# A cross-attention and mixture-of-experts kernel: the feed-forward's second product transposed, and the last batch's attention output turned by DMA

**Profiler page.** The page is one execution under the profiler, slowest core; times in us unless marked ns, Lnnn a source line. Parts: engine busy times, 40 slices in busy tenths (PEclk is TensorE's granted clock), DMA queues, the critical chain, the costliest instruction groups (busy, mean ns, idle before and its releaser), DMA issues.

```text
span 1533.4 us, 35984 instructions
## 1 busy us (share of the span) xinstructions
PE 1479.2 (96%) x15036; PEld 1120.3 (73%) x15036; DVE 1185.1 (77%) x2635; ACT 997.8 (65%) x1426; POOL 990.8 (65%) x507
## 2 busy tenths in 40 slices
PE   6899999999999999999999999999999999999978
PEld 5577777775668888786567887788566778877745
DVE  5888888846888888864788888884678888887255
ACT  5678888864157788875317888776514877787421
POOL 1589999961058988993008899997102899888400
PEclk9999999999999999999999999999999999999989
DMA  8122232211012222221002222221100122220000
GB/s 274 70 68 75 86 95 63 82 26 46 1 51 64 74 59 59 66 63 59 1 1 71 59 69 61 84 63 30 58 1 25 59 84 65 73 59 14 13 1 13
DMA packets 85235, 87.46 MB, mean 57 GB/s; under 512 B 58704, under 2 KB 76336, under 8 KB 85072
## 3 DMA queue, kind: packets, MB, share of 16 engines
q1 hardware_dynamic: 79504, 79.65, 17.5%
q10 hardware_dynamic: 5568, 5.51, 1.3%
HBM read 70.46 MB, written 1.84 MB: 47 GB/s over the span
## 4 chain that ended last, share of the span: by engine, by line
PE 86%; POOL 4%; DVE 3%; ACT 3%; issue 1%; DMA 1%; SPq 1%; DVEq 0%; ACTq 0%
PE o_ps L1119 28%; PE sc_ps L1096 25%; PE sc_ps L1035 17%; PE a_ps L1070 8%; PE a_ps L1035 4%; POOL p_hl L465 3%; ACT p_f L568 1%; DMA w<-in_wo 1%; PE o_ps L1070 1%; DVE sc_ps L851 1%; PE a_ps L1074 1%; POOL keys L454 1%; POOL keys L458 1%; DVE xn L794 1%; ACT p_hl L563 1%
## 5 line engine op out<-in xcount | busy, mean ns | idle before, releaser
L465 POOL TENSOR_TENSOR p_hl<-p_f,p_hl 125x896 f16<-125x896 f32 x384 | 720.0, 1895 | 366.9 <-ACT p_f L568 366.8
L1119 PEld LDWEIGHTS o_ps<-keys,p_hl 125*128 125x128 f16 x9216 | 532.4, 98 | 72.1 <-POOL p_hl L465 0.6
L1119 PE MATMUL o_ps<-keys,p_hl 125*128 125x129 f16 (+3 forms) x9216 | 562.0, 213 | 0.5 <-POOL p_hl L465 0.5
L1096 PE MATMUL sc_ps<-q_all,keys 128*125 128x448 f16 x2304 | 531.1, 355 | 7.6 <-ACT p_f L568 7.6
L851 DVE SCALAR_TENSOR_TENSOR sc_ps<-sc_ps,mask_c,shift_b 125x896 f32<-125x896 f32 x384 | 444.4, 1158 | 75.5 <-PE sc_ps L1096 64.5
L563 ACT ACTIVATE p_hl<-sc_ps 125x896 f16<-125x896 f32 x384 | 352.3, 917 | 194.9 <-DVE sc_ps L851 190.2
L794 DVE CUSTOM_DVE_ANT_0 xn<-a_ps,mask_b 128x500 f32<-128x500 f32 x609 | 396.2, 673 | 37.7 <-PE a_ps L1070 34.5
L1096 PEld LDWEIGHTS sc_ps<-q_all,keys 128*125 128x125 f16 x2304 | 297.2, 137 | 114.4 <-ACT p_f L568 12.1
L568 ACT ACTIVATE p_f<-sc_ps 125x896 f32<-125x896 f32 x384 | 351.3, 915 | 13.6 <-POOL p_hl L465 13.5
L1070 PE MATMUL a_ps<-keys,q_all 128*128 128x500 f16 x609 | 222.7, 374 | 12.1 <-ACT keys L520 6.6
L690 ACT ACTIVATE p_f<-sc_ps 128x448 f32<-128x448 f32 x56 | 30.5, 544 | 182.4 <-PE sc_ps L1035 182.4
(11 more groups left out here) (136 smaller groups left out, 1247.8 us busy)
## 6 DMA issues: line engine op xcount, KB each, us to landing
ct_f<-in_ctxT SPq DMA_DIRECT2D x32, 750.0 KB, 4.2
c_f<-in_ctx SPq DMA_DIRECT2D x32, 750.0 KB
mask_u<-in_maskT SPq DMA_DIRECT2D x32, 187.5 KB
q_all<-in_wqT SPq DMA_DIRECT2D x4, 512.0 KB, 8.4
w<-in_wo SPq DMA_DIRECT2D x2, 1024.0 KB, 14.0
p_f<-in_x ACTq DMA_DIRECT2D x4, 448.0 KB, 3.6
xg<-in_x ACTq DMA_DIRECT2D x4, 448.0 KB, 3.6
out<-xg ACTq DMA_DIRECT2D x4, 448.0 KB, 3.2
```

The lines of the kernel that those rows point to most:

```text
L465: nc.gpsimd.tensor_tensor(p_hl[0:SP, k % NPB, 1, :], p_f[0:SP, k % 2, :], p_hl[0:SP, k % NPB, 0, :], ALU.subtract).then_inc(p_ready, 1)
L1096: mm = nc.tensor.matmul(sc_ps[k % 2][0:SP, a, 0:HALF], ct[u][kp][:, keys_k], q_all[:, b % GB, qp, a * HALF:(a + 1) * HALF], start=n_pass = ...
L1119: mm = nc.tensor.matmul(o_ps[:, bank, at:at + c1 - c0], p[:, t * 128:(t + 1) * 128], cv[u][0:SP, k, c + c0:c + c1], start=k == 0 and t in ...
```

**Starting point.**

| what | value |
|---|---|
| time, median of 3 runs (lowest to highest) | 1536.88 us (1536.01 to 1536.98) |
| the profiled execution: its time; its span | 1535.23 us; 1533.4 us |
| TensorE matmul busy, granted clock over the span | 1479.2 us (96%), 0.995 |
| VectorE, ScalarE, GpSimd busy | 1185.1 us (77%), 997.8 us (65%), 990.8 us (65%) |
| chain of work that ended last: share of TensorE, GpSimd, VectorE, ScalarE | 86%, 4%, 3%, 3% |
| window 784 to 788 us (a feed-forward): TensorE busy, VectorE busy | 4.00 us, 3.46 us |
| VectorE's reduction of a segment of 500 scores (L794), mean | 0.673 us |
| TensorE idle until VectorE's output update (L1001), over the span | 1.9 us |
| ScalarE's copy that makes the high part of a batch's output (L553), median | 0.952 us |

**Reference program.**

```python
q = layernorm(x) @ Wq; k = ctx @ Wk; v = ctx @ Wv          # k, v repeated for 16 heads
attn = softmax(where(mask, q @ k.T / sqrt(128), -inf))
x = x + tanh(g_xattn) * ((attn @ v) @ Wo)
X = layernorm(x)
s = sigmoid(X @ gate_w.T); idx = top_k(s + router_bias, 2); w = s[idx] / sum(s[idx])
y = sum_e w_e * (silu(X @ W1[e]) * (X @ W3[e])) @ W2[e]    # 8 experts, width 176
shared = (silu(X @ sw1.T) * (X @ sw3.T)) @ sw2.T           # width 352
x = x + tanh(g_ffn) * (y + shared)
```

**Modification.**

`down` has the weights as the stationary operand and the hidden values as the moving one: six matmuls of 448 columns for each hidden tile, where there were twelve of 256, and the result has the model width on the partitions. The residual and the store follow in that layout (`x2t`, loaded from a transposed copy of x that the host lays out; the output is turned back on the host), beside the old `xg`, which still feeds the layer norm. The eighth batch's output is turned by DMA as the others', after ScalarE's and GpSimd's split, and the projection takes the eighth batch later. The weights' pieces move from chunks 8 to 11 to chunks 7 to 10.

```diff
-PART_SLOTS = [(i, k) for i in range(1, GB - 1) for k in range(8, NC)]
+PART_SLOTS = [(i, k) for i in range(1, GB - 1) for k in range(7, NC - 1)]
-PROJ_SUM, PROJ_OUT, PROJ_BACK, NEXT_X_AT = 2, 6, 11, 6
+PROJ_SUM, PROJ_BACK, NEXT_X_AT = 2, 10, 6
+        x2t = stage[:, 0:KD * GT].rearrange("p (k n) -> p k n", k=KD)
 # SyncE
-                if b >= 3 and (b - 3) % GB < GB - 1:
+                if b >= 3 and b % GB != 2:
                     out_back(b - 3)
+                if b >= 3 and b % GB == 1:
+                    out_back(b - 2)
 # GpSimd, the group's end
                 run(g)
+                o_lo(g * GB + GB - 1)
                 if has_next:
                     first_keys(g * GB + GB)
 # ScalarE, the group's end (load_residual for later groups: in the first batch, chunk 3)
                 normalise(b_last)
-                for j in range(N_O):
-                    out_turn(j, (g + 1) * GROUP_TURNS - N_O + j + 1, j)
+                split_o(b_last)
+                if g == 0:
+                    act.wait_ge(w_ready, N_PARTS)
+                    load_residual(0)
                 if has_next:
                     load_next(g + 1)
...
+            def load_residual(g):
+                act.dma_start(x2t[:, :, :], xT[:, bass.ds(g * GT, GT)].rearrange("(k p) n -> p k n", k=KD)
+                              ).then_inc(x_in, 16)
 # VectorE
-                for j in range(N_O):
-                    out_turn(g, j, j)
...
-                dve.wait_ge(x_in, g * 16 + 16)
+                dve.wait_ge(x_in, g * 32 + 32)
+                for k in range(KD):
+                    dve.wait_ge(proj_copied, g * KD + k + 1)
+                    nc.vector.scalar_tensor_tensor(x2t[:, k, :], proj_t[:, k, :], gates[:, 0:1], x2t[:, k, :],
+                                                   ALU.mult, ALU.add)
...
-                for t in range(NT):
-                    acc = a_ps[0:TT, t // 2, (t % 2) * D:(t % 2 + 1) * D]
-                    nc.vector.scalar_tensor_tensor(xg[0:TT, t, :], acc, gates[0:TT, 1:2], xg[0:TT, t, :],
+                for k in range(KD):
+                    nc.vector.scalar_tensor_tensor(x2t[:, k, :], a_ps[:, k, 0:GT], gates[:, 1:2], x2t[:, k, :],
                                                    ALU.mult, ALU.add).then_inc(y_ready, 1)
 # TensorE
-                project(0, range(PROJ_SUM, PROJ_OUT), slice(0, GB - 1))
-                for j in range(N_O):
-                    take("out", j, g, GB, 0, 0, next_turn0 - N_O, j + 1)
-                project(0, range(PROJ_OUT, PROJ_BACK), slice(0, GB - 1))
-                pe.wait_ge(a_used, next_turn0)
-                project(0, range(0, PROJ_BACK), slice(GB - 1, GB))
-                project(0, range(PROJ_BACK, H), slice(0, GB)).then_inc(proj_full, 1)
-                project(1, range(0, NEXT_X_AT), slice(0, GB))
+                project(0, range(PROJ_SUM, H), slice(0, GB - 1))
+                project(1, range(0, NEXT_X_AT), slice(0, GB - 1))
                 if has_next:
                     transpose_x(ln_next)
-                project(1, range(NEXT_X_AT, H), slice(0, GB)).then_inc(proj_full, 1)
+                project(1, range(NEXT_X_AT, PROJ_BACK), slice(0, GB - 1))
+                pe.wait_ge(ot_in, (b_last + 1) * 32)
+                project(0, range(0, H), slice(GB - 1, GB)).then_inc(proj_full, 1)
+                project(1, range(0, PROJ_BACK), slice(GB - 1, GB))
+                project(1, range(PROJ_BACK, H), slice(0, GB)).then_inc(proj_full, 1)
...
-                    for t in range(NT):
-                        acc = a_ps[0:TT, t // 2, (t % 2) * D:(t % 2 + 1) * D]
-                        hid = [h_hl[:, j % 2, p, t * TT:(t + 1) * TT] for p in range(2)]
-                        mm = product(acc, hid, [w[:, j, :] for w in w2_hl], j == 0 and t % 2 == 0, j == NH - 1,
-                                     skip_group_check=True)
+                    for k in range(KD):
+                        mm = product(a_ps[:, k, 0:GT], [w[:, j, k * 128:(k + 1) * 128] for w in w2_hl],
+                                     [h_hl[:, j % 2, p, 0:GT] for p in range(2)], j == 0, j == NH - 1)
```

More of the change, by code:

```diff
@@ L69 @@
 ROUTER_HEADS = {3: (10,), 4: (11,), 6: (12, 13)}
-N_M, N_O = N_SEG + 1 + len(ROW_SLOTS), 2
-GROUP_TURNS = N_M * GB + N_O
+N_M = N_SEG + 1 + len(ROW_SLOTS)
+GROUP_TURNS = N_M * GB
 PART = HID // 2
-PART_SLOTS = [(i, k) for i in range(1, GB - 1) for k in range(8, NC)]
+PART_SLOTS = [(i, k) for i in range(1, GB - 1) for k in range(7, NC - 1)]
 X_AFTER = 5
@@ L101, in turn_plan, with build @@
     return plan
-def build(nc, x, ctx, ctxT, mask, maskT, g_xattn, g_ffn, wqT, wkT, wvT, wo, gateT, rbias, w1, w3, w2, ident, pick,
+def build(nc, x, xT, ctx, ctxT, mask, maskT, g_xattn, g_ffn, wqT, wkT, wvT, wo, gateT, rbias, w1, w3, w2, ident, pick,
           expand, before, low, out):
@@ L244, in build @@
         o_act = sem("o_act")
-        ot_hi = sem("ot_hi")
         o_hi_ready = sem("o_hi_ready")
@@ L394, in out_back @@
             def out_back(b):
-                g, i = divmod(b, GB)
-                n = g * (GB - 1) + i + 1
+                i, n = b % GB, b + 1
                 for p, ready in enumerate((o_hi_ready, o_lo_ready)):
@@ L424, in _ @@
                 run(g)
-            for b in range(B - 3, B - 1):
+            for b in range(B - 3, B):
                 out_back(b)
@@ L459, in split_c, with o_lo @@
                                         ).then_inc(split_done, 1)
+            def o_lo(b):
+                pool.wait_ge(o_hi_ready, b + 1)
+                nc.gpsimd.tensor_tensor(o_hl[:, 1, :], o_f[:, :, :].rearrange("p j d -> p (j d)"), o_hl[:, 0, :],
+                                        ALU.subtract).then_inc(o_lo_ready, 1)
             def batch(g, i, u, v, first, last):
@@ L467, in batch @@
                     if not first and k == O_LO:
-                        pool.wait_ge(o_hi_ready, g * (GB - 1) + i)
-                        nc.gpsimd.tensor_tensor(o_hl[:, 1, :], o_f[:, :, :].rearrange("p j d -> p (j d)"), o_hl[:, 0, :],
-                                                ALU.subtract).then_inc(o_lo_ready, 1)
+                        o_lo(b - 1)
                     if not last and k == POOL_CT:
@@ L538, in masks, with split_o @@
                                      ).then_inc(mask_ready, 1)
[L540 to L552, removed]
+            def split_o(b):
+                act.wait_ge(o_ready, b + 1)
+                act.wait_ge(o_act, b + 1)
+                if b > 0:
+                    act.wait_ge(ot_in, b * 32)
                 nc.scalar.activation(o_hl[:, 0, :], o_f[:, :, :].rearrange("p j d -> p (j d)"), ACT.Copy
@@ L571, in normalise @@
             def normalise(b):
-                g, i = divmod(b, GB)
                 act.wait_ge(dve_o, b * 2 + 2)
-                if i > 0:
-                    act.wait_ge(o_lo_ready, g * (GB - 1) + i)
+                if b > 0:
+                    act.wait_ge(o_lo_ready, b)
                 for t in range(3):
@@ L615, in batch @@
                                       ).then_inc(x_in, 16)
+                        if g > 0:
+                            load_residual(g)
                     if k == LAG - 1 and not first:
@@ L618, in batch @@
                     if k == O_HI and not first:
-                        split_o(g, i - 1)
+                        split_o(b - 1)
                     next_keys(k, 0)
@@ L695, in group @@
                     exponentials(g * GB + GB, 0, True)
-                act.wait_ge(y_ready, g * NT + NT + 1)
-                act.dma_start(out[bass.ds(g * GT, GT), :].rearrange("(t p) n -> p t n", p=TT), xg[0:TT, :, :]
+                act.wait_ge(y_ready, g * KD + KD + 1)
+                act.dma_start(out[:, bass.ds(g * GT, GT)].rearrange("(k p) n -> p k n", k=KD), x2t[:, :, :]
                               ).then_inc(stored, 16)
@@ L830, in normalise @@
                 dve.wait_ge(dve_o, b * 2 + 2)
-                if b % GB > 0:
-                    dve.wait_ge(o_lo_ready, b // GB * (GB - 1) + b % GB)
+                if b > 0:
+                    dve.wait_ge(o_lo_ready, b)
                 nc.vector.tensor_tensor(o_f[:, 3:6, :], six[:, 1, :, 0:DV],
@@ L836, in normalise @@
                                         ).then_inc(o_ready, 1)
[L838 to L843, removed]
             def add_shift(b, k, u, turns):
@@ L911, in group, with first_queries @@
                 dve.wait_ge(x2_ready, g * NT + NT)
+                def first_queries():
+                    if has_next:
+                        queries(g + 1, range(0, ROOT_AT))
+                layer_norm(ln_own, xg, first_queries)
                 if has_next:
-                    layer_norm(ln_own, xg, lambda: queries(g + 1, range(0, ROOT_AT)))
                     queries(g + 1, range(ROOT_AT, TURN_X_AT))
@@ L917, in group @@
                 else:
-                    layer_norm(ln_own, xg)
                     split_x(ln_own)
@@ L1075, in take @@
```

(26 more changed lines are left out.)

**After the run.** The kernel needs nearly the same time, 0.3% less.

The changed kernel takes 1531.01 us, the median of six runs (1530.68 to 1533.11), beside 1536.34 us for the kernel before in six runs. The ratio is 0.997, with a 95% interval of 0.996 to 0.998: faster by 5.3 us, half of the 11 us that the prediction's sum gave, and 0.01 us above its range.

The account below looks back on a forecast made before the run. TensorE was taken to bound the kernel, with VectorE close behind in the feed-forward. The terms 9.9 - 1 + 3.1 - 0.7 - 1.5 + 1 gave about 11 us, from 1536.9 to 1525.5 us, 8 in 10 between 1520 and 1531.

Parts of the forecast that it names:

- the one on the weights' pieces: In the first group's batches: moving the pieces takes GpSimd work away from a batch's end; counted as no gain.
- `down` with the weights stationary: Feed-forward: six matmuls of 448 columns take 1.13 us, 0.18 us less in each of 14 tiles and four groups: 9.9 us.
- 1 us for VectorE: Feed-forward of the three groups preparing the next: VectorE's reductions share a bank with TensorE, losing perhaps 1 us of the gain.
- Two wider output updates for four: Output updates after the feed-forward: two wider ones replacing four save about 1 us in all.
- The projection: Groups' ends: seven transposes go, saving 3.1 us in all; a rise from 33 to 78 narrow matmuls gives back 0.7 us.
- 56-column matmuls are cheap: Projection: each takes 0.027 us, and one with a 392-column matmul costs about as much as one of 448.
- transpose by DMA: Groups' ends: the eighth batch's output lands 7 us after the last weighted sum, hidden behind 12 us of TensorE's matmuls.
- 1.5 us lost over three groups: Groups' ends: the next input's load shares the DMA with the transposes and comes late, losing 1 to 2 us.

**Why the prediction was wrong.**

The failed step is the one on the weights' pieces: "The weights' move takes GpSimd work away from a batch's end; I give it nothing." A piece is a part of the feed-forward weights that ScalarE and GpSimd split between the 12 chunks of a batch, and the change moved the pieces one chunk earlier. Most of the missing time went there. With the pieces alone put back at chunks 8 to 11 the changed kernel took 1526.14 us instead of 1531.01, and with them alone moved the kernel before took 1541.06 us instead of 1536.18. Both medians give 4.9 us, against the 10 us that the rest of the change brings; 4.3 to 4.4 us of it stand in the batches of the first group, where the pieces are, and the remainder at the start.

The main cause is where GpSimd's part of a piece then stands: behind chunk 8's low part of the exponentials, soon after the split of the context rows (3.02 us). GpSimd is 65% busy over the whole, but at that place it is more than a chunk behind, and the two buffers of 32-bit exponentials are both in use. The piece, 1.86 us, delays chunk 9's low part, and ScalarE waits 1.12 us before chunk 11's exponentials; the total of this wait rose from 13.5 to 21.9 us. TensorE, the engine that bounds the time, then waits for the keys that ScalarE converts next (7.4 us instead of 6.6) and for GpSimd's low parts themselves (1.9 us instead of 0.5). These two add 2.2 us; the rest of the 4.3 us is not traced wait by wait. With GpSimd's part alone one chunk later the time fell to 1523.38 us. So the move joined two opposite things. From batch 0 to the first projection the traces have 272.0 us before, 276.3 us after, and 267.9 us with GpSimd's part alone put back: GpSimd's earlier pieces cost 8.4 us there, and ScalarE's earlier pieces give 4.1 us, because the conversion of keys comes earlier at the batch's end: TensorE waits 2.5 us for keys instead of 6.6, and a batch takes 34.1 us instead of 34.9. In the measured times the two halves are 7.6 and 2.8 us, as the starts and the ends of the executions differ too.

The other terms:

- `down` with the weights stationary, 0.18 us less in each of 56 steps, 9.9 us, less 1 us for VectorE, whose reductions take turns with TensorE in one bank. The matmuls came as computed (1.13 us for six). In the three groups that prepare the next, a step between tiles fell by 0.15 us (4.19 to 4.04), and the end hardly shortens (8.48 to 8.31 us from the last reduction's matmul to the next group's first scores): of its last two `down` products one runs beside VectorE's work, off the chain of waits, and the other went from 1.49 to 1.29 us. By the stage from the gates' transpose to the next group's second chunk the gain is 1.78 us a group, 0.70 short of the full 2.48 (14 tiles at 0.18), so about 2.1 us were lost and not 1.
- Two wider output updates for four, 1 us in all. From the gates' transpose to the end the last group fell by 3.30 us, 0.8 more than the 2.48; the updates at the end of its chain went from 1.65 to 1.27 us, and the rest of the 0.8 is not separated. In the other three groups no net gain is seen: TensorE's wait for the update fell from 1.9 to 0.7 us in all, but the first batch of the next group is 0.17 us longer, with TensorE's wait for ScalarE's exponentials up from 7.6 to 9.3 us over the execution (9.0 with the pieces put back).
- The projection, 3.1 - 0.7 = 2.4 us. It fell by 0.65 us in three groups, and in the first too once the next input's load was issued ahead of the residual's: 2.6 us. That 56-column matmuls are cheap held: the last group's 17.38 us, less 72 matmuls of 392 columns at 0.166 us and 18 of 448 at 0.189, leave about 0.026 us for each of 78. No transpose by DMA was waited for.
- 1.5 us lost over three groups, as the next input's load was to come late beside the transposes. It was 1.24 us, in the first group alone, and for another reason, so the size agrees by luck: there the new residual's load stands ahead of the input's in ScalarE's queue. With the two exchanged the loss was gone; in the other groups the input came in time, beside the same transposes.

Without the pieces' move the sum of 11 us stood against 10.0 us measured. That is close in part by luck, since the terms missed in both directions.

The start was 1.0 us longer in the changed kernel's profile. TensorE ran at half clock there from 29.3 to 32.7 us, after waiting for the output weights' load. The start does not touch the weights' pieces, which come from batch 1 on, and the kernel before has executions of both kinds, so this stretch is at least not new with the change. All six executions of the changed kernel have a mean clock that fits such a stretch, though, and whether the change makes it more frequent is not shown.

The Trainium skill, "TensorE: Matmul & The Clock Gate", section "Wait — 56ns, not 53.3ns?", says that back-to-back matmuls of N columns at full clock start N / 2.4 GHz plus about 2.5 ns apart, and never less than about 25 ns; the trace agrees with the first, with 0.189 us for 448 columns, 0.109 for 256, 0.166 for 392 and 0.026 for 56, and no matmul here is short enough to show the floor.

**What to carry to other kernels.**

A short extra task on an engine with time to spare on average is priced by its place: look for the engine's longest instruction nearby, and ask how many chunks of buffer its reader has behind it. When one slot number moves work on two engines, take the two apart; here, in the first group's batches, one half gave 4 us and the other cost 8. A kernel's change at its groups' ends can be read stage by stage, and stages that the change does not touch show how much of a difference is the start.

**What the runs showed of the hardware.**

A stretch in which TensorE ran at half clock near the start went with a loss of over 1 us. Four of the six profiles have one between 28.6 and 33.1 us, and they reach batch 0 at 59.1 to 59.8 us; the two without reach it at 57.9 and 58.1. Here is the stretch in the windows of the changed kernel and, in the second fence, with the pieces put back (window; busy us of TensorE, its weight loads, VectorE, ScalarE, GpSimd; granted clock; DMA share; GB/s):

```profile
29.30:32.70 3.40, 3.40 (x10) 1.83 (x9) 0.69 (x2) 1.74 (x3) 1.15 (x1) 0.50 1.02 412
```

```profile
29.30:32.70 3.40, 3.40 (x18) 2.04 (x18) 1.25 (x4) 2.19 (x4) 1.16 (x1) 1.00 1.02 413
```

The first got 10 matmuls through at 1.2 GHz and the second 18 at 2.4. Just before, TensorE had waited for the output weights: 2.1 to 2.6 us in the four profiles with the stretch, 1.5 and 1.6 us in the two without.

The four are the kernels with moved pieces. In all executions the mean granted clock is 0.995 where the profile has no such stretch, and 0.994 or 0.993 where it has one or two. By that sign the kernel before had a stretch in four of eight executions and the changed kernel with the pieces put back in two of four, and these took 1.6 and 2.0 us longer in the mean than the others; with moved pieces it was 15 of 16. Why it is more frequent there stays open.

A second stretch stands in the profile of the kernel before with the pieces alone moved: half clock from 271.0 to 274.4 us, after TensorE had waited 1.5 us for keys. Its batch 6 took 36.33 us. The changed kernel had the same wait of 1.5 us at this place without a fall of the clock, and its batch 6 took 34.73 us.

Two loads on one issuing queue landed in the order in which they were issued: behind the residual's 448 KB the input landed 4.8 us after its issue, ahead of it 3.8 us. The Trainium skill, "DMA: Bandwidth & Descriptors", section "Queues, rings and completion order", says that an engine's descriptors are consumed in ring order, but that completion is not guaranteed in that order; the order of the landings here agrees with the first, and no run here shows the second.
